# Reporting gathered rows part by part, and moving weight products, in a four-layer graph network

## What was changed

1. `gather_ends`: GpSimd issued all 25 gathers, and then waited for each part and reported it. Now it reports part b - 1 right after it has issued the gathers of part b.
2. Graph attention (e3 and e4): the small steps between the edges and the first large product ran once over all nodes, as 15 whole steps in series. Now they are nine steps per part inside the wave, with fewer operations: the row that nodes without edges gather now holds a very low maximum (written once by a DMA), so that masking by `live` is gone; the two exponentials are one, and so are the two final products.
3. Weight products: of what ran ahead of the first wave, only the gate biases stay. The preparation for the second layer and for graph attention runs on VectorE after the first wave, and the products that fold the norm's centering into the FFN's weights run after the second edge stage. Their whole steps move in `STEPS` accordingly; the folds stand ahead of `e1.ends`.

```diff
 # gat_steps
-            (f"{p}.m", 1, WHOLE), ... (f"{p}.ws_n", 1, WHOLE),
+            f"{p}.m", f"{p}.top", f"{p}.edge_x", f"{p}.self_x", f"{p}.exp", f"{p}.den", f"{p}.den2", f"{p}.rden",
+            f"{p}.share",
             f"{p}.num", f"{p}.hs", f"{p}.agg", f"{p}.sum", f"{p}.act"]
 # STEPS, ahead of the first wave
-        ("mean", 1), ("mean2", 1), ("gb", 1), ("a.wb", 4), ("cen", 1), ("g.att", 4),
-        ("p.turn", 1), ("p.copy", 1), ("p.copy2", 1), ("p.fold", 1), ("p.out", 1), ("p.out2", 1),
...
+        ("mean", 1), ("mean2", 1), ("gb", 1), ("cen", 1), ("p.gates", 1), ("p.gate", 1), ("p.gate_n", 1))]
 # STEPS, after the first wave
-       "skip", "skip_out", ("e1.edges", 0, WHOLE), "e1.ends",
+       "skip", "skip_out"]
+    + [(n, k, WHOLE) for n, k in (
+        ("r.square", 1), ("r.pieces", 3), ("r.high", 1), ("r.add1", 1),
...
+        ("s.half2", 1), ("s.odd", 1), ("e1.edges", 0),
+        ("p.turn", 1), ("p.copy", 1), ("p.copy2", 1), ("p.fold", 1), ("p.out", 1), ("p.out2", 1),
+        ("p.cols", 1), ("p.norm", 1), ("g.comp_out", 1))]
+    + ["e1.ends",
 # gather_ends
+            def landed(b):
+                lo, hi = PARTS[b]
+                pool.wait_ge(moved[b], 16 * (hi - lo) * (moves[0] + 1))
+                turn(pool, f"{e}.ends", b)
+                pool.sem_inc(part_done[b], 1)
...
                     pool.indirect_dma_start(R[:, i, 0:k], None, out_d[e], bass.IndirectOffsetOnAxis(
                         ap=last[e][:, i:i + 1], axis=0)).then_inc(moved[b], 16)
+                if b:
+                    landed(b - 1)
+            landed(len(PARTS) - 1)
             moves[0] += 1
-            for b, (lo, hi) in enumerate(PARTS):
-                pool.wait_ge(moved[b], 16 * (hi - lo) * moves[0])
-                turn(pool, f"{e}.ends", b)
-                pool.sem_inc(part_done[b], 1)
 # TensorE
+        def gates_tensor(pe):
+
+            turn(pe, "p.gates")
+            for k in range(3):
+                mm = pe.matmul(PM[:, k:k + 1], w("w_ih", k * D, D), col[:, 1:2], start=True, stop=True)
+            mm.then_inc(whole_done, 1)
...
             turn(pe, "p.turn")
-            pe.wait_ge(part_done[len(PARTS) - 1], PART_BEFORE["hn_out"] + 1)
+            pe.wait_ge(SEM["e1", "evac"], 2 * GROUPS)
...
-            weights_tensor(pe)
+            gates_tensor(pe)
             for name, b, c, tiles in wave("e0.turn", "skip_out"):
...
             edges_tensor(pe, "e1")
+            weights_tensor(pe)
             for name, b, c, tiles in wave("a.den", "gn.sum"):
 # VectorE
+        def graph_weights(dve, e, name, b, tiles):
+            H2, n = HEADS3, tiles.stop - tiles.start
+            dn, un, sn = (R[:, tiles, D + k * H2:D + (k + 1) * H2] for k in range(3))
+            own, top, den_, out = (s8[:, k, tiles, 0:H2] for k in (1, 2, 5, 3))
+            what = name.split(".")[1]
+            turn(dve, name, b)
+            if what == "m":
+                op = nc.vector.tensor_tensor(top, un, sn, ALU.max)
...
+            op.then_inc(part_done[b], 1)
...
             weights_vector(dve)
-            groups_vector(dve)
...
+            attention_vector(dve)
+            groups_vector(dve)
             edges_vector(dve, "e1")
+            fold_vector(dve)
             for name, b, c, tiles in wave("a.den", "gn.sum"):
...
-            for name, b, c, tiles in wave("e4.num", "y_row"):
-                if name == "e4.num":
-                    over_heads(name, b, tiles, R, 4, H2)
+            for name, b, c, tiles in wave("e4.m", "y_row"):
+                if name in GRAPH_WEIGHTS:
+                    graph_weights(dve, "e4", name, b, tiles)
+                elif name == "e4.num":
+                    over_heads(name, b, tiles, R, 7, H2)
 # ScalarE
-            weights_of_nodes("e4")
-            for name, b, c, tiles in wave("e4.num", "y_row"):
-                if name.startswith("n3."):
+            for name, b, c, tiles in wave("e4.m", "y_row"):
+                if name == "e4.exp":
+                    one(name, b, s8[:, 6, tiles, 0:2 * HEADS3], s8[:, 4, tiles, 0:2 * HEADS3], ACT.Exp)
+                elif name.startswith("n3."):
```

More of the change, by code:

```diff
@@ L146 @@
     + ["q", "q_row", ("q_spread", 0, None), "kv0", "kv0_row", "kv1", "kv1_row", ("kv_table", 0, None),
-       "skip", "skip_out", ("e1.edges", 0, WHOLE), "e1.ends",
+       "skip", "skip_out"]
+    + [(n, k, WHOLE) for n, k in (
+        ("r.square", 1), ("r.pieces", 3), ("r.high", 1), ("r.add1", 1),
+        ("r.low", 1), ("r.add2", 1), ("r.col", 1), ("r.out", 1),
+        ("w.hi", 1), ("w.rest", 1), ("w.mid", 1), ("w.rest2", 1), ("w.lo", 1), ("w.a", 1), ("w.b", 1), ("w.c", 1),
+        ("a.wb", 4), ("g.att", 4), ("g.bias", 2),
+        ("s.part", 2), ("s.before_part", 1), ("s.group", 1), ("s.half", 1), ("s.even", 1), ("s.next_group", 1),
+        ("s.half2", 1), ("s.odd", 1), ("e1.edges", 0),
+        ("p.turn", 1), ("p.copy", 1), ("p.copy2", 1), ("p.fold", 1), ("p.out", 1), ("p.out2", 1),
+        ("p.cols", 1), ("p.norm", 1), ("g.comp_out", 1))]
+    + ["e1.ends",
        "a.den", "a.rden", "a.norm", "a.turn", "a.turned", "a.gate", "a.gate_out", "a.d1", "a.d2", "a.sum", "a.h",
@@ L162 @@
 LAG = 4
+GRAPH_WEIGHTS = [f"{e}.{n}" for e in ("e3", "e4") for n in (
+    "m", "top", "edge_x", "self_x", "den", "den2", "rden", "share")]
 LOADS = {"src": 16, "dst": 16 * 4, "weights": 16 * 6, "attributes": 16}
@@ L259, in gnn @@
         tiny = sb("tiny", [P, 1])
+        lowest = sb("lowest", [1, 2 * HEADS3])
         col = sb("col", [P, 24])
@@ L516, in gather_ends @@
         def gather_ends(pool, e):
+            def landed(b):
[3 more added lines that the diff above has]
+                pool.sem_inc(part_done[b], 1)
             k = KINDS[e]["out"]
-            pool.wait_ge(blank_rows, 16 * (2 if e in ("e0", "e1") else 5))
+            pool.wait_ge(blank_rows, 16 * (2 if e in ("e0", "e1") else 6))
             early = e in ("e2", "e3", "e4")
@@ L642, in weights_tensor @@
             turn(pe, "p.cols")
-            for k in range(3):
-                pe.matmul(cols[:, k:k + 1], w("w_ih", k * D, D), col[:, 1:2], start=True, stop=True)
             for k, name in enumerate(("fb2", "mlp_b")):
@@ L846, in structure_vector @@
             nc.vector.memset(tiny[:, :], 1e-7)
+            nc.vector.memset(lowest[:, :], LOW)
             nc.vector.memset(one_row[:, :], 1.0)
@@ L880, in weights_vector @@
             step("gb").tensor_tensor(col[:, 14:16], w("b_ih", 0, 2), w("b_hh", 0, 2), ALU.add).then_inc(whole_done, 1)
-            turn(dve, "a.wb")
-            nc.vector.tensor_tensor(beta_sum[:, 0:1], w("beta", 0, 1), w("beta", 2, 1), ALU.add).then_inc(
+            step("cen").tensor_tensor(cen[:, :], w("ident"), w("avg"), ALU.subtract).then_inc(whole_done, 1)
+            step("p.gate").tensor_tensor(gate_bias[:, 0:2], PM[:, 0:2], col[:, 14:16], ALU.add).then_inc(whole_done, 1)
+            step("p.gate_n").tensor_tensor(gate_bias[:, 2:3], PM[:, 2:3], w("b_ih", 2, 1), ALU.add).then_inc(
@@ L884, in weights_vector @@
                 whole_done, 1)
[L885 to L919, removed]
@@ L920, in weights_vector, with attention_vector, step @@
-            step("w.c").scalar_tensor_tensor(We_kv[:, :], We_lo[:, :], w("we_part", 2, 1, K_ATTR), We_f[:, :],
-                                             ALU.mult, ALU.add).then_inc(whole_done, 1)
+        def attention_vector(dve):
+            def step(name):
+                turn(dve, name)
+                return nc.vector
             slots, K = w("iota", p=K_RANK), K_RANK
@@ L942, in weights_vector @@
                 whole_done, 1)
+            step("w.hi").tensor_copy(We_hi[:, :], We_f[:, :]).then_inc(whole_done, 1)
+            step("w.rest").tensor_tensor(We_f[:, :], We_f[:, :], We_hi[:, :], ALU.subtract).then_inc(whole_done, 1)
+            step("w.mid").tensor_copy(We_mid[:, :], We_f[:, :]).then_inc(whole_done, 1)
+            step("w.rest2").tensor_tensor(We_f[:, :], We_f[:, :], We_mid[:, :], ALU.subtract).then_inc(whole_done, 1)
+            step("w.lo").tensor_copy(We_lo[:, :], We_f[:, :]).then_inc(whole_done, 1)
+            step("w.a").tensor_scalar(We_f[:, :], We_hi[:, :], w("we_part", 0, 1, K_ATTR), None, ALU.mult).then_inc(
+                whole_done, 1)
+            step("w.b").scalar_tensor_tensor(We_f[:, :], We_mid[:, :], w("we_part", 1, 1, K_ATTR), We_f[:, :],
+                                             ALU.mult, ALU.add).then_inc(whole_done, 1)
+            step("w.c").scalar_tensor_tensor(We_kv[:, :], We_lo[:, :], w("we_part", 2, 1, K_ATTR), We_f[:, :],
+                                             ALU.mult, ALU.add).then_inc(whole_done, 1)
+            turn(dve, "a.wb")
+            nc.vector.tensor_tensor(beta_sum[:, 0:1], w("beta", 0, 1), w("beta", 2, 1), ALU.add).then_inc(
+                whole_done, 1)
+            nc.vector.tensor_tensor(beta_sum[:, 1:2], w("beta", 1, 1), w("beta", 2, 1), ALU.subtract).then_inc(
+                whole_done, 1)
```

(79 more changed lines are left out.)

## What the kernel has to compute

```python
x = layernorm(x + gated_recurrent(x, W_msg, w_ih, w_hh, ...))   # sum of x[src] per dst
x = layernorm(x + transformer_conv(x, edge_attr_10, ...))       # 8 heads, softmax per dst, then
                                                                # graph norm and a 4x wide FFN
x = layernorm(x + softmax_aggregate(x, edge_attr_128, ...))     # softmax per dst and channel
h = relu(gat_conv(x, W1, ...) + x @ Wsk1 + bsk1)                # 2 heads, self loops
x = layernorm(x + gat_conv(h, W2, ...) + h @ Wsk2 + bsk2)

def gat_conv(x, W, att_src, att_dst, b, src, dst):
    h = (x @ W).reshape(n, H, C)
    s, d = concat(src, loops), concat(dst, loops)
    e = leaky_relu(a_s[s] + a_d[d], 0.2)
    p = exp(e - segment_max(e, d)[d])
    alpha = p / (segment_sum(p, d)[d] + 1e-16)
    return segment_sum(h[s] * alpha, d).reshape(n, H * C) + b
```

## Baseline

| | |
|---|---|
| Median of three runs | 3360.73 us (3357.36 to 3361.23) |
| Profiled execution | 3369.17 us, span 3367.3 us |
| VectorE (DVE) busy | 2533.5 us, 75% of the span |
| GpSimd (POOL) busy | 2336.7 us, 69% |
| TensorE (PE) busy | 2335.4 us, 69% |
| ScalarE (ACT) busy | 1904.7 us, 57% |
| Mean granted TensorE clock | 0.842 of full speed |

### One profiled run, no edit

The page is one execution under the profiler, slowest core; times in us unless marked ns, Lnnn a source line. Parts: engine busy times, 40 slices in busy tenths (PEclk is TensorE's granted clock), DMA queues, the critical chain, the costliest instruction groups (busy, mean ns, idle before and its releaser), DMA issues.

```text
span 3367.3 us, 62445 instructions
## 1 busy us (share of the span) xinstructions
PE 2335.4 (69%) x14450; PEld 1829.0 (54%) x14450; DVE 2533.5 (75%) x3166; ACT 1904.7 (57%) x3635; POOL 2336.7 (69%) x2164
## 2 busy tenths in 40 slices
PE   2343345789999995867666656777777567777775
PEld 2333333467777772445555543666666556666663
DVE  5434334569999995268888865999999659999995
ACT  2111111657777773657667665777777447777772
POOL 7777774377777772077777775777777577777772
PEclk8555556989999997867878877999999879999998
DMA  7555552267777771146666653778778458777772
GB/s 252 130 128 128 124 131 84 67 174 210 209 210 210 210 210 48 31 138 193 188 179 193 188 177 102 204 209 213 211 214 213 117 165 214 207 208 213 208 207 55
DMA packets 653451, 570.00 MB, mean 169 GB/s; under 512 B 72094, under 2 KB 597844, under 8 KB 652858
## 3 DMA queue, kind: packets, MB, share of 16 engines
q0 software_dynamic: 88336, 220.66, 25.4%
q1 hardware_dynamic: 298106, 175.62, 20.0%
q10 hardware_dynamic: 266928, 172.84, 16.2%
HBM read 385.82 MB, written 183.22 MB: 169 GB/s over the span
## 4 chain that ended last, share of the span: by engine, by line
PE 26%; DMA 25%; POOL 23%; issue 15%; ACT 6%; DVE 3%; ACTq 1%; SPq 1%; DVEq 0%; POOLq 0%
DMA sums_d<-rows_out 23%; POOL rows_in L554 21%; PE PS L700 6%; PE PS L761 3%; PE PS L693 3%; PE PS L562 3%; PE PS L744 2%; PE PS L698 2%; DMA rows_in<-e_table,src 1%; ACT clip L1202 1%; ACT rows_out L1231 1%; PE PS L682 1%; POOL R L536 1%; ACT L1704 1%; PE PS L722 1%
## 5 line engine op out<-in xcount | busy, mean ns | idle before, releaser
L554 POOL DMA_INDIRECT rows_in<-e_table,src x1568 | 1741.6, 1111 | 612.9 <-issue 445.6
L1225 ACT ACTIVATE rows_out<-PS 128x512 f32<-128x512 f32 x490 | 291.0, 594 | 542.2 <-PE PS L761 532.9
L1099 DVE TENSOR_TENSOR_SCAN den<-rw,den,pw 128x512 f32<-128x512 f32 x388 | 497.3, 1282 | 95.4 <-PE PS L761 92.1
L1099 DVE TENSOR_TENSOR_SCAN num<-rw,num,pv 128x512 f32<-128x512 f32 x388 | 490.9, 1265 | 0.0
L1202 ACT ACTIVATE clip<-xd 128x512 f32<-128x512 f32 x784 | 484.5, 618 | 5.1 <-DVE xd L1077 3.8
L554 POOL DMA_INDIRECT rows_in<-in_x,src x392 | 392.7, 1002 | 128.3 <-issue 118.2
L721 PE MATMUL PS<-W,rows_in 128*128 128x128 f32 x784 | 229.9, 293 | 269.5 <-ACT one_hot L1180 267.0
L761 PE MATMUL PS<-W,num 128*128 128x128 f32 x1960 | 368.2, 320 | 41.8 <-ACT rows_out L1225 24.4
L1025 DVE TENSOR_TENSOR_SCAN num<-flag_b,num,PS 128x512 f32<-128x512 bf16 x97 | 124.1, 1279 | 281.4 <-PE PS L761 281.4
L761 PEld LDWEIGHTS PS<-W,num 128*128 128x128 f32 x1960 | 270.5, 165 | 97.7 <-issue 87.5
L665 PE MATMUL PS<-W,rows_in 128*128 128x128 f32 x392 | 108.4, 432 | 279.7 <-DMA rows_in<-in_x,src 269.9
(11 more groups left out here) (311 smaller groups left out, 4885.7 us busy)
## 6 DMA issues: line engine op xcount, KB each, us to landing
win<-e_window SPq DMA_DIRECT2D x1176, 64.0 KB
sums_d<-rows_out ACTq DMA_DIRECT2D x196, 268.0 KB
sums_d<-rows_out ACTq DMA_DIRECT2D x98, 512.0 KB, 2.9
flag_b<-flags_d SPq DMA_DIRECT2D x294, 128.0 KB
sums_d<-rows_out ACTq DMA_DIRECT2D x98, 272.0 KB
sums_d<-rows_out ACTq DMA_DIRECT2D x98, 256.0 KB, 2.5
rows_in<-e_table,src POOLq DMA_INDIRECT x1568
S<-in_ea SPq DMA_DIRECT2D x98, 256.0 KB
```

Of the source, the lines that this page charges most:

```text
L554: pool.indirect_dma_start(rows_in[:, x.r, j, 0:k], None, table_d[e], bass.IndirectOffsetOnAxis(ap=src[:, c:c + 1], axis=0)).then_inc(SEM[e ...
L1099: nc.vector.tensor_tensor_scan(out[:, s, :], rw[:, s, :], x, init, ALU.mult, ALU.add).then_inc(SEM[e, n], 1)
L1225: nc.scalar.activation(rows_out[:, s, :, 0:D], bank(b).rearrange("p (c d) -> p c d", d=D), ACT.Copy).then_inc(SEM[e, "evac"], 1)
```

## Expected

The prediction took the waves between edge stages, where engines idle or work in short serial chains, as almost wholly on the path setting the end: -16 - 2 - 9 - 9 - 5 = -41 us, giving 3320 us, range 3302 to 3338.

## On the chip

The edit saved 1.5% of the run time.

The changed kernel takes 3308.55 us (median of four runs, 3307.13 to 3309.81) against 3360.85 us before: a ratio of 0.9847, with a 95% interval of 0.9829 to 0.9864, 52.3 us less. The profiled execution took 3308.78 us, its span 3307.0 us. That of the kernel before had been 8.3 us above its own median; of the 60.3 us between the two spans, those 8 are not the change's.

A forecast was written before the change was run, and what follows sets the result against it.

The forecast's parts named there:

- The first wave: After the first edge stage: moving VectorE's serial weight products away starts the wave some 16 us sooner, moved steps costing nothing: -16 us.
- The second wave: After the second edge stage: earlier reports save about 9 us, weight products now ahead of the gathers cost 7: -2 us.
- The third wave: After the third edge stage: gathered rows are reported part by part there too, an estimated -9 us.
- Graph attention: Both attention layers: first large product 12 us earlier, less 3 us per layer for small VectorE steps; -9 us for the first.
- the last layer: Wave after the last edge stage: about three ScalarE table loads of 1.28 us on the path also charged, leaving -5 us.

The follow-up runs named there:

- e0: Not a run: the first of the kernel's five edge stages; the wave after it took 176.5 us before the change and 155.6 us after.

## Looking back

### Why the prediction was nearly right

**The main cause.** Forecast was 3320 us, 41 us less; measured were 3308.55 us, 52.3 us less. The gain comes from the stretches between the edge stages: the five waves of node steps together went from 607.5 to 556.9 us. The engines had as much to do (VectorE was busy for 2536.1 us, before 2533.5); TensorE and VectorE idle for less time before most of the waves, above all because rows that GpSimd has gathered are reported part by part and the steps behind them take them part by part. With only the reports of gathered rows put back to the end, the waves were 36.9 us longer and the ratio to the old kernel rose from 0.9847 to 0.9946; with only the small attention steps made whole again 20.6 us longer, 0.9925; with only the weight products back in front 7.3 us longer, 0.9896. These are sums over the five stretches; the three add up to more than 50.6 us because they need each other: reports part by part, alone in the old kernel, gave a ratio of 0.9971, since the other steps still waited for all parts or for the weights.

**The first wave: right in kind, too small in size.** The prediction put the wave 16 us sooner, because VectorE's serial weight steps held it. The first transpose came 16.3 us sooner after the last scan, and with only the weights put back in front it returned from 19.2 to 35.1 us after that scan. The weights alone do not make the 16 us, though, as the prediction had it: with only the reports put back to the end the first transpose came 24.4 us after the scan, so about 5 of the 16 need the part reports as well.

The stretch lost 20.9 us, 4.6 more than its start. The term left out TensorE's clock: TensorE used to sit idle for 9.22 us and then started the wave at a granted clock of 0.64 in its first 12 us, its first pair of products taking 2.04 us; now it idles 0.57 us, the clock is 1.00, and the pair takes 1.10 us. With only the reports put back to the end, which brought 5.83 us of idle time back, the pair took 2.05 us again. From the first transpose to the last product of the wave went 100.9 and 101.3 us in the two traces that start at full speed, and 104.1 to 104.5 in the four that start at half speed, so the clock is worth about 3.6 of the 4.6 us. The Trainium skill's page "TensorE: Matmul & The Clock Gate" says (Part 1) that the throttled state is the default and activity releases it; the trace agrees, with half speed after those gaps and full speed without one.

The rest nearly cancels. The prediction put the moved VectorE steps at nothing; they cost 2.1 us: the second stage's first matrix product now waits for the last of them, and from the wave's last product to the first spread of query rows goes 16.9 to 17.0 us in the three traces that have them there, and 14.9 to 15.0 in the three that have them in front, the one with only the weights put back among them. From there to the stage's first scan the trace after took 3.1 us less (18.4 against 21.5), but the six traces vary from 18.0 to 21.5 there and none shows why, so that gain is not put down to the change; for the forecast it is luck.

**The second wave: right, as a cancellation.** The prediction set 9 us saved by early reports against 7 us for weight products that now precede the gathers. With the products back in front this stretch became 7.3 us shorter, and with the reports alone in the old kernel it was 7.8 us shorter than before. Together they leave -0.4 us.

**The third wave: about right.** Predicted -9 us, measured -7.3: VectorE's first step waited 8.14 us instead of 14.41. What is left is ScalarE, which has its own last stores, a square and a table load to do first, however early the rows are reported.

**Graph attention: the starts right, one charge right, one wrong.** The prediction had the first large product 12 us earlier in each of the two layers. It is 12.3 and 12.0 us earlier. The two halves of the change share this: with only the reports put back to the end the product came 12.2 and 11.2 us after the last scan, between the 19.3 and 17.7 of before and the 7.0 and 5.8 of after; with only the small steps made whole again it came no earlier than before. The prediction then charged 3 us per layer for eight more small VectorE steps per part. That charge did not show. In the first of the two layers the rest of the stretch, from the first large product on, took 70.6 us after and 72.4 before; over all traces it took 69.9 to 70.8 with steps per part and 68.4 to 72.4 with whole steps. The small steps take 0.1 to 0.2 us each, and VectorE has waits of up to 3.82 us for TensorE's products beside them; that they hide there is argued.

In the last layer the prediction charged some 4 us more, for about three table loads on the path. The rest of the stretch became 4.0 us longer, 51.9 us against 47.9. It took 47.9 us in all three traces with whole steps and 51.9 to 54.5 in the three with steps per part. There the exponential of one part alternates with the reciprocal root of another, and ScalarE loads its tables seven times instead of once. Four of the seven stand on the chain of work that ended last, where one stood before; three more loads of 1.28 us are 3.8 of the 4.0 us. So the loads were priced rightly, and the 3 us for the small steps in each layer were charged for nothing: -14.1 and -7.9 us were measured where -9 and -5 stood.

The Trainium skill's page "ScalarE: Activation LUTs" (What ACT_TABLE_LOAD costs) gives about 1283 ns for a load and about 1380 ns for a drain, 2.66 us a switch. The trace agrees on the load, 1283 ns in the mean of seven; it does not show the drain. One load starts 0.12 us after the activation ahead of it (3271.53 plus 0.60, then 3272.25), and the next activation 0.02 us after the load (3272.25 plus 1.28, then 3273.55). Six more loads went with 4.0 us more in this wave, not with the 16 us that six full switches would be by the page's figure, as an estimate.

**What stays open.** The 9.1 us by which the edge stages differ between the two traces are not explained; 19 runs of the old kernel on another chip alone covered 17 us. The runs that put one part back ran on that chip, where the changed kernel was not timed, so their totals are compared through ratios. Why the time from the first spread of query rows to the second stage's first scan varies is not shown either.

### What to carry to other kernels

When a list of steps gates several engines by counters, every step waits for all that stands before it; look for what stands ahead of a wave without being needed in it, and move that to where its engine idles and where nothing critical waits for its end. Reporting pieces early pays only if the consumers take pieces too: measure the two together. Price a removed idle gap as the gap plus what TensorE's clock loses behind it, and before mixing a function of another table into a pipelined loop, count the ScalarE table loads that fall on the longest chain.

### What was not expected of the hardware

GpSimd's queue runs ahead of its indirect DMAs. With only the reports put back to the end, behind the issue of all 25 gathers, the first report still came after 13 of them had run, with 12 to go: VectorE started at 1300.34 us, released by it, and the 14th gather started at 1300.41 us.

```profile
1284.19 0.94 POOL L540 DMA_INDIRECT R<-sums_d,last_e  x1 [35.58 <-DVE comp L968]
...
1300.41 0.94 POOL L540 DMA_INDIRECT R<-sums_d,last_e  x1 [0.31 <-POOLq L546]
```

So the old order cost the first part 16.2 us from the first gather, not the 31 us that 25 gathers at 1.25 us take, and the same 13 gathers lay ahead of the first report after e0 (532.74 to 548.92 us).
